# TensorE's order within a pair of rows turned, scores and probabilities handled in two pieces

### What does this kernel compute?

```python
def _L0_conv_ref(x, mask, w_q, w_k, w_v, w_g, b_g, w_b, w_o):      # x: (1, 192, 192, 64)
    bias = jnp.einsum('bijd,dh->bhij', x, w_b)
    q = jnp.einsum('brnd,dhe->brhne', x, w_q.reshape(d, h, dh))
    k = jnp.einsum('brnd,dhe->brhne', x, w_k.reshape(d, h, dh))
    v = jnp.einsum('brnd,dhe->brhne', x, w_v.reshape(d, h, dh))
    scores = jnp.einsum('brhie,brhje->brhij', q, k) * scale + bias[:, None]
    scores = jnp.where(mask[:, None, None, None, :], scores, jnp.float32(-1000000000.0))
    attn = jax.nn.softmax(scores, axis=-1)
    o = jnp.einsum('brhij,brhje->brhie', attn, v)
    o = o.transpose(0, 1, 3, 2, 4).reshape(b, n, n, h * dh)
    gates = jax.nn.sigmoid(x @ w_g + b_g)
    return o * gates @ w_o

x = x + _L0_conv_ref(_gn(x), ...)
```

### What was edited?

TensorE's step is turned: last keys' scores of pair p, output of p-3, gates and values of p, queries and keys of p+2, first keys' scores of p+1, attention of p. The other engines' steps are put in an order that goes with it. The probabilities of ScalarE (`probs`) and GpSimd (`biased`) are made in two instructions for each pair, one for each part of the scores. `o_copy` becomes two instructions, of which the first waits for no denominator. The projected output moves from bank 4 to free columns of banks 2 and 3, in two halves with one more set of 4 products.

```diff
@@ -129,10 +129,11 @@
         qk_ps = bank[:, QK_BANK:QK_BANK + 2, 0:UW]
         o_ps = [bank[:, O_BANK + r, 0:N] for r in range(2)]
         sum_ps = [bank[:, O_BANK + r, N:2 * N] for r in range(2)]
-        o_both = bank[:, O_BANK:O_BANK + 2, 0:N]
         gate_ps = bank[:, O_BANK:O_BANK + 2, 0:N]
         v_ps = bank[:, O_BANK:O_BANK + 2, N:N + 2 * HE]
-        out_ps = bank[:, QK_BANK, 0:PAIR]
+        OUT_AT = UW
+        HALF_OUT = PAIR // 2
+        out_ps = bank[:, 2:4, OUT_AT:OUT_AT + HALF_OUT]
         a_ps = bank[:, 0, :].rearrange("p (h c) -> p h c", h=H)
         TURN, NORM2_BANK, KEYS_A, KEYS_B = 2, 3, 4, 6
         norm2_ps = bank[:, NORM2_BANK, 0:UW]
@@ -274,7 +275,7 @@
         def natural(d):
             return duo(d).rearrange("p (j k c) -> p k j c", j=2, k=K3)
 
-        FIRST, STEADY, LAST = -1, 8, NP - 4
+        FIRST, STEADY, LAST = -2, 8, NP - 4
 
         def steps(eng, step):
 
@@ -336,8 +337,7 @@
                 steps(sp, step)
 
             sp.wait_ge(p_norm, 2)
-            for q in range(2):
-                duplicate(q, q)
+            duplicate(0, 0)
             by_bound(sp, moves)
             for par in range(2):
                 sp.wait_ge(stored[par], 16 * NP // 2)
@@ -377,23 +377,23 @@
             def products_by_bias(guard):
                 def gated(q, par):
                     pool.wait_ge(rec_ok, 2 * q + 2)
-                    pool.wait_ge(oc_ok, q + 1)
+                    pool.wait_ge(oc_ok, 2 * q + 2)
                     after(pool, out_mm, q - 1)
                     pool.tensor_tensor(o_gated[:, par, :].rearrange("p (r n) -> p r n", r=2), o_sb[:, par, :, :],
                                        rec[:, par, :, :], ALU.mult).then_inc(og_ok, 1)
 
-                def biased(q, par):
-                    pool.wait_ge(e_ok[1], q + 1)
-                    part = prob[:, par, HIGH, :, :].rearrange("p h u n -> p (h u n)")
-                    pool.tensor_tensor(part, part, ebias[:, :, :, :].rearrange("p h u n -> p (h u n)"),
-                                       ALU.mult).then_inc(p_high, 1)
+                def biased(q, par, part):
+                    pool.wait_ge(e_ok[part], q + 1)
+                    tile = probs_of(par, HIGH, part)
+                    table = ebias[:, :, 2, :] if part else ebias[:, :, 0:2, :].rearrange("p h u n -> p h (u n)")
+                    pool.tensor_tensor(tile, tile, table, ALU.mult).then_inc(p_high, 1)
 
                 def step(p, turn4):
                     par = turn4 % 2
-                    if guard and runs(p - 2):
-                        gated(p - 2, par)
                     if not guard and runs(p):
-                        biased(p, par)
+                        biased(p, par, 1)
+                    if not guard and runs(p + 1):
+                        biased(p + 1, 1 - par, 0)
                     if guard and runs(p):
                         for r in range(2):
                             pool.wait_ge(s_ok[0], p + 1)
@@ -403,8 +403,8 @@
                             pool.wait_ge(half_ok, 4 * p + 2 * r + 2)
                             apart(p)
                             pool.partition_all_reduce(half_top[:, r, :], half_in[:, r, :], P, RMAX).then_inc(top_ok, 1)
-                    if not guard and runs(p - 2):
-                        gated(p - 2, par)
+                    if runs(p - 1):
+                        gated(p - 1, 1 - par)
                 if not guard:
                     pool.wait_ge(ebias_ok, 1)
                 steps(pool, step)
@@ -492,9 +492,11 @@
                     act.activation(qk[:, par, :, :, :].rearrange("p a r n -> p a (r n)"), qk_ps, ACT.Copy).then_inc(qk_ok, 1)
 
                 def o_copy(q, par):
-                    act.wait_ge(den_ok, 2 * q + 2)
+                    act.wait_ge(pv_mm, q + 1)
                     after(act, og_ok, q - 1)
-                    act.activation(o_sb[:, par, :, :], o_both, ACT.Copy).then_inc(oc_ok, 1)
+                    act.activation(o_sb[:, par, 1, :], o_ps[1], ACT.Copy).then_inc(oc_ok, 1)
+                    act.wait_ge(den_ok, 2 * q + 1)
+                    act.activation(o_sb[:, par, 0, :], o_ps[0], ACT.Copy).then_inc(oc_ok, 1)
 
                 def values(p, par):
 
@@ -511,33 +513,41 @@
                 def probs_bare(p, par, part):
 
                     act.wait_ge(s_mm[part], p + 1)
+                    if part == 1:
+                        after(act, out_mm, p - 2)
                     after(act, pv_mm, p - 1)
                     act.activation(probs_of(par, HIGH, part), scored(HIGH, part), ACT.Exp).then_inc(e_ok[part], 1)
 
-                def probs(p, par):
-                    if guard:
-                        act.wait_ge(guarded, 2 * p + 2)
-                    else:
-                        act.wait_ge(s_ok[1], p + 1)
-                    part = prob[:, par, EVERY if guard else LOW, :, :].rearrange("p h u n -> p (h u n)")
-                    act.activation(part, part, ACT.Exp).then_inc(p_low, 1)
+                def probs_low(p, par, part):
+
+                    act.wait_ge(s_ok[part], p + 1)
+                    tile = probs_of(par, LOW, part)
+                    act.activation(tile, tile, ACT.Exp).then_inc(p_low, 1)
+
+                def probs_guarded(p, par):
+
+                    act.wait_ge(guarded, 2 * p + 2)
+                    tile = prob[:, par, :, :, :].rearrange("p h u n -> p h (u n)")
+                    act.activation(tile, tile, ACT.Exp).then_inc(p_low, 1)
 
                 def step(p, turn4):
                     par = turn4 % 2
                     nxt = 1 - par
+                    if runs(p - 1):
+                        o_copy(p - 1, nxt)
                     if runs(p):
-                        if not guard:
-                            probs_bare(p, par, 0)
+                        if guard:
+                            probs_guarded(p, par)
+                        else:
+                            probs_bare(p, par, 1)
+                            probs_low(p, par, 1)
                         gates(p, turn4)
                         values(p, par)
-                    if runs(p + 1):
-                        qk_copy(p + 1, nxt)
-                    if runs(p):
-                        if not guard:
-                            probs_bare(p, par, 1)
-                        probs(p, par)
-                    if runs(p - 1):
-                        o_copy(p - 1, nxt)
+                    if runs(p + 2):
+                        qk_copy(p + 2, par)
+                    if not guard and runs(p + 1):
+                        probs_bare(p + 1, nxt, 0)
+                        probs_low(p + 1, nxt, 0)
                 if not guard:
                     act.wait_ge(bias_ok, 4)
                     act.activation(ebias[:, :, :, :].rearrange("p h u n -> p (h u n)"),
@@ -665,6 +675,8 @@
                 def scores(p, par, part):
 
                     dve.wait_ge(s_mm[part], p + 1)
+                    if guard and part == 1:
+                        after(dve, out_mm, p - 2)
                     after(dve, pv_mm, p - 1)
                     heads = EVERY if guard else LOW
                     table = bias[:, heads, 2, :] if part else bias[:, heads, 0:2, :].rearrange("p h u n -> p h (u n)")
@@ -678,6 +690,8 @@
                     dve.wait_ge(g_ok, q + 1)
                     after(dve, rec_ok, 2 * q)
                     for r in range(2):
+                        if r == 1:
+                            dve.wait_ge(oc_ok, 2 * q + 1)
                         dve.scalar_tensor_tensor(out=den[:, r, :], in0=e_gate[:, four, r, :], scalar=1.0, in1=sum_ps[r],
                                                  op0=ALU.add, op1=ALU.mult).then_inc(den_ok, 1)
 
@@ -689,9 +703,12 @@
 
                 def residual(q, par):
                     dve.wait_ge(out_mm, q + 1)
+                    if not guard and runs(q + 3):
+                        dve.wait_ge(e_ok[1], q + 4)
                     after(dve, stored[par], 8 * (q - par))
                     dve.wait_ge(nat_in[par], 8 * (q - par) + 16)
-                    dve.tensor_tensor(o_out[:, par, :], out_ps, x_nat[:, par, :], ALU.add).then_inc(out_ok, 1)
+                    dve.tensor_tensor(o_out[:, par, :].rearrange("p (b w) -> p b w", b=2), out_ps,
+                                      x_nat[:, par, :].rearrange("p (b w) -> p b w", b=2), ALU.add).then_inc(out_ok, 1)
 
                 def halves(p, par):
 
@@ -715,21 +732,21 @@
                 def step(p, turn4):
                     par = turn4 % 2
                     nxt = 1 - par
-                    if runs(p):
-                        scores(p, par, 0)
-                    if runs(p - 2):
-                        reciprocals(p - 2, par, 0)
+                    if runs(p - 1):
+                        denominators(p - 1, (turn4 + 3) % DEEP)
                     if runs(p):
                         scores(p, par, 1)
-                    if runs(p - 2):
-                        reciprocals(p - 2, par, 1)
```

(54 more changed lines are left out.)

### Where does the old version spend its time?

How to read it: one execution, slowest core, us unless ns; L and a number is a source line. 1 busy time by engine, 2 the same in 40 slices (tenths; PEclk the granted TensorE clock), 3 DMA queues, 4 the chain that set the end, 5 groups by cost and what they waited for, 6 DMA issues and landing times.

```text
span 690.1 us, 32895 instructions
## 1 busy us (share of the span) xinstructions
PE 616.0 (89%) x13396; PEld 415.0 (60%) x13396; DVE 538.4 (78%) x942; ACT 487.8 (71%) x762; POOL 377.1 (55%) x244
## 2 busy tenths in 40 slices
PE   2677589999999999999999999999999999999994
PEld 2453256666666666666666666666666666666662
DVE  3897548887887788878888778887888877888885
ACT  2588777777777777777777777777777777777771
POOL 1335336665556655566555665556655566555663
PEclk9999889999999999999999999999999999999998
DMA  5920111222222222222222222222222222222221
GB/s 168 327 69 24 27 32 49 66 60 64 68 68 58 62 63 68 68 62 58 63 68 68 57 59 67 68 68 60 60 63 68 68 56 58 68 68 66 60 55 45
DMA packets 56739, 47.94 MB, mean 69 GB/s; under 512 B 7104, under 2 KB 56704, under 8 KB 56704
## 3 DMA queue, kind: packets, MB, share of 16 engines
q1 hardware_dynamic: 56704, 47.48, 25.5%
HBM read 19.14 MB, written 9.44 MB: 41 GB/s over the span
## 4 chain that ended last, share of the span: by engine, by line
PE 56%; ACT 14%; DVE 13%; issue 11%; SPq 2%; ACTq 1%; DMA 1%; DVEq 0%; POOL 0%; POOLq 0%
PE ps L899 21%; PE ps L907 12%; PE ps L864 8%; ACT v_keys L503 7%; PE ps L872 7%; DVE den L681 6%; PE ps L856 5%; ACT o_sb L497 5%; DVE gn_part L572 4%; PE ps L922 2%; DVE x_all L620 1%; SPq L311 1%; PE ps L882 1%; DMA x_all<-in_x 1%; ACT x_sq L475 1%
## 5 line engine op out<-in xcount | busy, mean ns | idle before, releaser
L388 POOL TENSOR_TENSOR prob<-prob,ebias 128x1152 f32<-128x1152 f32 x96 | 254.5, 2651 | 254.0 <-ACT prob L515 254.0
L688 DVE RECIPROCAL rec<-den 128x192 f32<-128x192 f32 x192 | 257.5, 1342 | 0.0
L671 DVE SCALAR_TENSOR_TENSOR prob<-ps,mask_f,bias 128x768 f32<-128x768 f32 x192 | 154.8, 806 | 52.4 <-PE ps L856 49.8
L856 PE MATMUL ps<-qk 32*64 32x192 f32 (+1 forms) x3072 | 146.4, 349 | 6.3 <-issue 4.4
L515 ACT ACTIVATE prob<-ps 128x768 f32<-128x768 f32 x192 | 126.0, 656 | 14.7 <-PE ps L856 11.7
L497 ACT ACTIVATE o_sb<-ps 128x384 f32<-128x384 f32 x96 | 47.1, 490 | 117.3 <-DVE den L681 117.3
L856 PEld LDWEIGHTS ps<-qk 32*64 32x64 f32 (+1 forms) x3072 | 84.8, 158 | 69.3 <-DVE prob L671 39.1
L899 PE MATMUL ps<-prob,v_keys 128*32 128x192 f32 x1536 | 102.6, 330 | 18.1 <-ACT v_keys L503 16.2
L523 ACT ACTIVATE prob<-prob 128x1152 f32<-128x1152 f32 x96 | 113.6, 1184 | 0.5 <-DVE prob L671 0.5
L681 DVE SCALAR_TENSOR_TENSOR den<-e_gate,ps 128x192 f32<-128x192 f32 x192 | 59.4, 351 | 68.5 <-PE ps L907 68.5
L899 PE MATMUL ps<-prob,ones_e 128*32 128x192 f32 x1536 | 102.7, 326 | 0.0
(11 more groups left out here) (112 smaller groups left out, 541.7 us busy)
## 6 DMA issues: line engine op xcount, KB each, us to landing
x_dup<-x_all SPq DMA_DIRECT2D x192, 96.0 KB, 2.1
x_all<-in_x SPq DMA_DIRECT2D x6, 1536.0 KB, 13.2
x_nat<-in_x SPq DMA_DIRECT2D x96, 96.0 KB, 1.9
out<-o_out SPq DMA_DIRECT2D x96, 96.0 KB, 1.6
wv_in<-in_L_conv_w_v SPq DMA_DIRECT2D x2, 32.0 KB, 3.2
wg_in<-in_L_conv_w_g SPq DMA_DIRECT2D x2, 32.0 KB, 2.5
wq_sb<-in_L_conv_w_q SPq DMA_DIRECT2D x1, 32.0 KB, 6.9
wk_sb<-in_L_conv_w_k SPq DMA_DIRECT2D x1, 32.0 KB, 4.2
```

The lines of the kernel that those rows point to most:

```text
L388: pool.tensor_tensor(part, part, ebias[:, :, :, :].rearrange("p h u n -> p (h u n)"), ALU.mult).then_inc(p_high, 1)
L671: dve.scalar_tensor_tensor(out=probs_of(par, heads, part), in0=scored(heads, part), scalar=mask_f[:, part:part + 1], in1=table, op0=ALU.mu ...
L688: dve.reciprocal(rec[:, par, r, :], den[:, r, :]).then_inc(rec_ok, 1)
L856: last = pe.matmul(dst, qk[rows, par, 1, r, keys], qk[rows, par, 0, r, :], start=True, stop=True, tile_position=(E * h, at))
```

### What were the times without the change?

| | us |
|---|---|
| median of three runs | 691.9 (690.26 to 692.55) |
| the profiled execution's own time | 691.95 |
| its span in the profile | 690.1 |
| TensorE (PE) products busy | 616.0 (89%) |
| VectorE (DVE) busy | 538.4 (78%) |
| ScalarE (ACT) busy | 487.8 (71%) |
| GpSimd (POOL) busy | 377.1 (55%) |
| mean granted TensorE clock | 0.983 of full |

### Faster or slower?

The edit saved 4.1% of the run time.

| | before | after |
|---|---|---|
| median of four runs, us | 692.2 (690.26 to 692.98) | 662.5 (661.75 to 663.78) |
| ratio, 95% interval | 1 | 0.9585 (0.9565 to 0.9604) |
| span of the profiled execution, us | 690.1 | 660.7 |
| PE products busy | 616.0 (89%) | 612.7 (93%) |
| DVE busy | 538.4 (78%) | 544.2 (82%) |

What follows compares the result with a forecast made beforehand. Before, a loop between four engines took 6.15 us a pair; after, a loop through VectorE would take 5.76. Saving 0.39 us for 96 pairs, 37 us, less about 1 at the ends: 691.9 - 36 = 656 us, 8 in 10 within 641 to 677.

Steps and rivals of the forecast that it cites:

- Both waits should be covered: TensorE's waits after attention, for both denominators (0.63 us) and the output's copy (0.50 us), and later for the values, would be covered.
- The time of a pair is set by another loop, through VectorE, 5.76 us: Denominators, gates to queries and keys, first scores, their reading and second reciprocal sum to 5.68 us; 0.08 of hand-overs makes 5.76.
- 0.39 us for each of 96 pairs: Gain per pair, 6.15 us before less 5.76 after, 37 us in all.
- The 1 us that was to go back at the ends: At the ends of the pipeline, about 1 us of the 37 us gain would be lost.
- ScalarE closes a loop of 6.3 us: Rival: ScalarE, with two more instructions and second denominator awaiting its first copy, ends late; about 706 us; chance of slower 0.10.

### Why was the prediction right in kind, and 6.5 us too low?

The forecast was 656 us, within 641 to 677, and faster; the kernel took 662.5, which lies in the range.

**The main cause of the gain.** In the kernel before, TensorE's products of one pair waited for other engines in two places: for ScalarE to copy the values ahead of the attention (12.1 us in 65 pairs), and, less, for the denominators and the copy of the output ahead of the gates (3.9 us). In the changed kernel both are 0.0, and over 500 us in the middle of the trace its products are busy for 499.39 us where they were for 476.07. The first scores now stand between values and attention and cover the wait there; the copy of the output in two pieces shortens the way to the gates. The chain of waits is then TensorE from end to end: 5.80 us a pair, the sum of its own products, where a pair in the loop took 6.17 before. Over the 84 pairs of the loop the two traces differ by 29.0 us, of 29.4 us in the whole span.

**"Both waits should be covered": right, but not by the cover that was named.** Neither stands in the chain of the changed kernel any more. The prediction gave last scores and output behind the attention as the cover of the wait ahead of the gates, and said that only first scores filled it before. But the output stood there before as well: output and first scores filled 0.49 + 0.93 = 1.42 us, and last scores and output fill only 0.51 + 0.56 = 1.07 now. So the order alone makes that cover shorter, and the split copy has to make the wait shorter too. The runs show that the parts belong together. The split copy alone, put into the kernel before, gave 681.7 us of 692: it took away the idle time ahead of the gates and left the 12 us ahead of the attention. The changed kernel with one copy that waits for both denominators took 704.9 us, and with the probabilities in one piece 762.0 us, both slower than before the change. No run had the old order with both splits, so what the order is worth behind them isn't measured; in the kernel before GpSimd had 0% of the chain of waits, so its instruction in one piece held up next to nothing there.

The new order puts the attention into the same step as the last scores of its own pair, 3.04 us behind them, where a whole step lay between before. The prediction said nothing of what the pieces of the probabilities are for. Made whole, GpSimd's instruction of 2.61 us started only when ScalarE had read the last scores, the attention waited for it each time (4.03 us behind the last scores), and a pair took 6.86 us. The Trainium skill, Perfetto Trace Analysis, section Optimizing Scalar/DVE Operations, has this rule of ScalarE and VectorE: if they "aren't saturated, but are causing bubbles on other engines, breaking up instructions may allow work to be completed sooner". The runs agree, for GpSimd too: with the pieces the kernel takes 662.5 us and without them 762.0, though ScalarE's busy time rose from 487.8 to 525.9 us and GpSimd's from 377.1 to 394.3 with the whole change.

**"The time of a pair is set by another loop, through VectorE, 5.76 us": this step failed.** The loop (denominators, gates to queries and keys, first scores, their reading, the second reciprocal) exists, but it lies just under the limit that binds. With the reciprocals replaced by a multiplication the time didn't move (662.7 us), so VectorE's loop doesn't set it. With 8 of TensorE's products a pair left out it fell by 10.5 us, to 652.0, and there the loop appeared in the chain at 5.70 us. With both edits it fell by 28.8 us, to 633.7. So TensorE at 5.80 us and the loop at 5.70 stand side by side: taking work off either engine alone brings nothing or a third, off both the whole. What the prediction left out is the plain sum of TensorE's own products. It could be read from the trace of before: in the steps ahead of the loop the chain is already TensorE alone, 5.92 us a pair with 0.10 us of issue, which leaves 5.82 us of TensorE's own products, above the 5.76 of the loop. The added products of the output, which the prediction did not price either, lie on that limit: 0.56 us and not 0.49. The attention's first part got as much shorter, 1.44 us and not 1.51, so the sum hardly changed (5.82 and 5.80). That the loop's 5.76 us came so near the time of a pair is luck: the limit that binds happens to lie beside it.

**"0.39 us for each of 96 pairs": the size was off in both factors.** A pair in the loop gained 6.17 - 5.82 = 0.35 us, and only 84 pairs stand in the loop. Of the 0.35 us, 0.25 are what the loop cost over the written-out steps before the change; after it the two take about the same (5.82 and 5.81). The other pairs took 5.92 us before and had hardly a wait to lose (5.81 after); with both ends of the pipeline they gave 0.4 us in place of the 12 x 0.39 = 4.7 reckoned. The 1 us that was to go back at the ends was too small for that. Of the miss in the span, about 4 us lie in the loop and 3 outside it.

**"ScalarE closes a loop of 6.3 us": it didn't come.** ScalarE still has idle time in each pair (busy for 419 of the 500 us from 120 to 620), and the split of its copy is what keeps the loop short. Without that split the loop was 6.25 us, near the figure, but for the copy's place behind both denominators and not for ScalarE's load.

What stays open: why a pair took 6.17 us within the loop and 5.92 outside it, before the change. Of the 0.35 us gained in the loop, 0.25 are this difference. The chain shows small instructions of the queues of ScalarE and VectorE (0.02 to 0.05 us, with a piece of issue of 0.29) in the loop and none in the written-out steps, but no run took them away alone, and that they are the cause is not shown.

### What carries over to other kernels?

Before trusting a new limit, add up the bounding engine's own work for one step; here it was 5.80 us, over the loop that looked decisive at 5.76. A reorder and the splits that go with it have to be judged together: two of the parts, when taken out singly, left a kernel slower than the one before the change. When two limits lie within 0.1 us of each other, relieving one shows little, and only an experiment that relieves both tells what stands behind them.

### What did the runs show of the hardware?

With the reciprocals replaced, VectorE's multiplication of 128x192, with both inputs in SBUF, took 0.35 us when it started ahead of GpSimd's, but 0.73 when GpSimd was already at work. In the timeline of that run it starts at 404.63, while GpSimd's multiplication runs until 405.14, and ends at 405.36:

```profile
401.14 0.35 DVE L702 TENSOR_TENSOR rec<-den 128x192 f32<-128x192 f32 x1
...
404.14 1.00 POOL L389 TENSOR_TENSOR prob<-prob,ebias 128x384 f32<-128x384 f32 x1
...
404.63 0.73 DVE L702 TENSOR_TENSOR rec<-den 128x192 f32<-128x192 f32 x1
...
```

The reciprocal, with one input, ran beside GpSimd at 1295 to 1345 ns in both kernels. The Trainium skill, SBUF — State Buffer, section Who interferes with whom, says that a `tensor_tensor` with both inputs in SBUF contends with GpSimd's reads. This trace agrees: the multiplication that came second ends 0.22 us behind GpSimd's. So replacing a slow instruction of one input by a short one of two inputs isn't all gain where GpSimd is busy.

A copy from PSUM by ScalarE took 0.49 us for 384 columns and 0.33 for 192: the split costs 0.17 us more of ScalarE's time a pair, and it was worth 42.4 us (704.9 against 662.5), as it shortened the way from the denominators to the gates.
